# Attention over a paged cache: where the softmax's inverse row sums are multiplied in

**Trace summary.** The page is one execution under the profiler, slowest core; times in us unless marked ns, Lnnn a source line. Parts: engine busy times, 40 slices in busy tenths (PEclk is TensorE's granted clock), DMA queues, the critical chain, the costliest instruction groups (busy, mean ns, idle before and its releaser), DMA issues.

```text
span 176.1 us, 3050 instructions; the slowest of 8 cores (174.3 to 176.1 us)
## 1 busy us (share of the span) xinstructions
PE 161.6 (92%) x999; PEld 137.9 (78%) x999; DVE 149.4 (85%) x319; ACT 123.4 (70%) x328; POOL 139.6 (79%) x151
## 2 busy tenths in 40 slices
PE   6999399698699799999999999999999999999992
PEld 2468388586577698888998899889987998997891
DVE  3736198997999989999999999999999996788741
ACT  2227179578868486879797879787978785786550
POOL 6860058869999899999999999999999999994050
PEclk9999969999999999999999999999999999999999
DMA  2799958999969226538999455505002400150001
GB/s 59 212 233 289 318 150 233 295 314 338 371 187 330 81 30 269 182 118 229 250 319 309 121 208 164 197 13 225 4 0 32 208 6 0 15 223 0 4 0 60
DMA packets 12517, 29.03 MB, mean 165 GB/s; under 512 B 852, under 2 KB 5206, under 8 KB 11478
## 3 DMA queue, kind: packets, MB, share of 16 engines
q1 hardware_dynamic: 10704, 22.55, 40.4%
q0 software_dynamic: 1792, 6.29, 12.1%
q10 hardware_dynamic: 6, 0.00, 0.0%
HBM read 27.53 MB, written 1.31 MB: 164 GB/s over the span
## 4 chain that ended last, share of the span: by engine, by line
PE 43%; DVE 34%; DMA 11%; issue 5%; POOL 3%; ACT 2%; DVEq 0%; POOLq 0%
DMA w_raw<-qkv_w_t 7%; DVE probs L864 5%; DVE pT_lo L876 5%; DVE w_lo L846 4%; DVE w_lo L840 4%; DVE wo_lo L851 4%; DMA probs<-adapter_w_t,adapter_at 3%; PE ps_late L1179 3%; PE ps_scores L1163 3%; PE ps_early L1217 3%; PE ps_late L1181 3%; PE ps_late L1180 3%; DVE kT_lo L942 3%; PE ps_early L1244 3%; PE ps_out L1284 3%
## 5 line engine op out<-in xcount | busy, mean ns | idle before, releaser
L420 POOL TENSOR_SCALAR probs<-probs,row_inv 128x640 f32<-128x640 f32 x32 | 36.5, 1143 | 2.2 <-DVE row_inv L872 2.0
L593 ACT ACTIVATE probs<-probs,lowest 128x640 f32<-128x640 f32 x32 | 26.6, 833 | 10.3 <-DVE lowest L864 10.3
L1179 PE MATMUL ps_late<-w_lo,yT_hi 128*128 128x256 f32 x88 | 26.0, 296 | 2.7 <-DVE w_lo L840 2.2
L864 DVE CUSTOM_DVE_ANT_0 probs<-ps_scores,mask,rstd 128x640 f32<-128x640 f32 x28 | 24.5, 875 | 3.8 <-PE ps_scores L1163 2.8
L414 POOL TENSOR_TENSOR wo_lo<-wo_raw,wo_hi 128x512 fp32r<-128x512 f32 x16 | 20.7, 1302 | 8.7 <-ACT wo_hi L588 8.7
L1180 PE MATMUL ps_late<-w_hi,yT_hi 128*128 128x256 f32 x88 | 24.9, 283 | 0.0
L1181 PE MATMUL ps_late<-w_hi,yT_lo 128*128 128x256 f32 x88 | 24.8, 282 | 0.0
L570 ACT ACTIVATE w_hi<-w_raw 128x512 fp32r<-128x512 f32 (+1 forms) x36 | 18.7, 584 | 4.1 <-DMA w_raw<-qkv_w_t 4.1
L840 DVE TENSOR_TENSOR w_lo<-w_raw,w_hi 128x512 fp32r<-128x512 f32 (+1 forms) x24 | 17.8, 787 | 3.7 <-ACT w_hi L570 3.7
L588 ACT ACTIVATE wo_hi<-wo_raw 128x512 fp32r<-128x512 f32 x32 | 19.0, 632 | 2.8 <-PE ps_out L1288 2.8
L851 DVE TENSOR_TENSOR wo_lo<-wo_raw,wo_hi 128x512 fp32r<-128x512 f32 x16 | 19.7, 1242 | 1.2 <-ACT wo_hi L588 1.2
(11 more groups left out here) (177 smaller groups left out, 475.8 us busy)
## 6 DMA issues: line engine op xcount, KB each, us to landing
wo_raw<-out_w_t SPq DMA_DIRECT2D x8, 1024.0 KB, 6.0
w_raw<-qkv_w_t SPq DMA_DIRECT2D x7, 1024.0 KB, 11.1
w_raw<-qkv_w_t SPq DMA_DIRECT2D x8, 512.0 KB, 9.2
w_raw<-qkv_w_t POOLq DMA_DIRECT2D x2, 512.0 KB, 8.5
kt_turned<-kt_raw SPq DMA_DIRECT2D x1, 1024.0 KB, 4.6
probs<-x_t SPq DMA_DIRECT2D x1, 256.0 KB, 4.0
out<-out_sb SPq DMA_DIRECT2D x2, 128.0 KB, 1.8
kv_raw<-kv_cache,kv_at POOLq DMA_INDIRECT x8, 8.9
```

The costliest lines, as they stand in the source:

```text
L420: pool.tensor_scalar(row, row, row_inv[:, n % 2, h:h + 1], 1.0, ALU.mult, ALU.mult).then_inc(normed, 1)
L593: act.activation(row, row, ACT.Exp, bias=lowest[:, n % 2, h:h + 1], scale=-1.0, accum_out=row_sum[:, n % 2, h:h + 1]).then_inc(exp_done, 1)
L864: dve.tensor_tensor_reduce(probs[:, s, h, :].rearrange("p (j k) -> p j k", j=2), score_banks(n, h)[:, :, 0:KHALF], mask[:, :].rearrange("p ...
L1179: pe.matmul(psum, yT_hi[:, c, :], w_lo[:, c, columns], start=(c == 0), stop=False)
```

**Timings so far.**

| what | before |
|---|---|
| time, median of 3 runs (lowest to highest) | 177.36 us (176.86 to 177.64) |
| profiled execution, span of its slowest core (all cores) | 176.1 us (174.3 to 176.1) |
| busy: TensorE, VectorE, ScalarE, GpSimd | 161.6, 149.4, 123.4, 139.6 us |
| GpSimd on the normalisation (L420) | 36.5 us in 32 instructions |
| chain that ended last: TensorE, VectorE, DMA, GpSimd | 43%, 34%, 11%, 3% |
| DMA | 29.03 MB, mean 165 GB/s |

**Reference program.**

```python
x = x + einsum('bij,bkj->bik', x, weight[adapter_ids])          # y
q, k, v = y @ Wq.T, y @ Wk.T, y @ Wv.T                          # 32, 8, 8 heads of 128
q, k = rope(rmsnorm(q, q_norm_w)), rope(rmsnorm(k, k_norm_w))
scores = einsum('bqhd,bkhd->bhqk', q, [cached k, k]) * SCALE    # 640 keys, masked
probs = softmax(scores)
o = einsum('bhqk,bkhd->bqhd', probs, [cached v, v])
out = y + o @ Wo.T
```

**Modification.** The probabilities stay unnormalised. VectorE inverts a group's four row sums in one instruction, into a 32-column tile, and turns this by 32 x 32 blocks, so that the inverses stand in rows. Four transfers store the rows to DRAM, and a fifth one spreads the 512 numbers to all partitions (`inv_all`). VectorE multiplies the values' result out of PSUM with them into `o_scaled`; ScalarE takes the high part and, but for the last group, GpSimd the low part from there. One of VectorE's two `wo_low` pieces of a step moves to GpSimd, except for the last group.

```diff
 # sync: transfers
+            def store_inverses(n):
+                sp.wait_ge(inv_done, n + 1)
+                row = inv_rows[n].rearrange("(h q) -> h q", h=QPG)
+                for b in range(P // SQUARE):
+                    sp.dma_start(row[:, b * SQUARE:(b + 1) * SQUARE], inv_turned[b * SQUARE:b * SQUARE + QPG, n % 2, :]
+                                 ).then_inc(inv_stored, 16)
+            def spread_inverses(n):
+                sp.wait_ge(inv_stored, 16 * (P // SQUARE) * (n + 1))
+                if n >= 1:
+                    sp.wait_ge(scaled, n)
+                sp.dma_start(inv_all[:, :], inv_rows[n].partition_broadcast(P)).then_inc(inv_loaded, 16)
...
-            for g in range(3, GROUPS + 3):
-                if g - 3 >= 2:
+            for g in range(3, GROUPS + 4):
+                n = g - 4
+                if n >= 0:
+                    store_inverses(n)
+                    spread_inverses(n)
+                if 2 <= g - 3 < GROUPS:
                     load_wo(g - 3)
 # gpsimd
-            def normalise(n, h):
-                pool.wait_ge(inv_done, QPG * n + h + 1)
-                row = probs[:, n % 2, h, :]
-                pool.tensor_scalar(row, row, row_inv[:, n % 2, h:h + 1], 1.0, ALU.mult, ALU.mult).then_inc(normed, 1)
+            def outputs_low(p):
+                pool.wait_ge(oT_hi_done, O_PIECES * (p + 1))
+                low, high = (oT[:, :, :].rearrange("p h s -> p (h s)") for oT in (oT_lo, oT_hi))
+                pool.tensor_tensor(low, o_scaled, high.bitcast(F32), ALU.subtract).then_inc(oT_lo_done, 1)
...
                 if cur:
                     cached_v_low(n)
-                    normalise(n, 2)
-                    normalise(n, 3)
+                if prev:
+                    outputs_low(p)
 # scalar, outputs_high
-                    act.wait_ge(pv_done, KC * (p + 1) + (KC * half if p == LAST else 0))
+                    act.wait_ge(scaled, p + 1 + (half if p == LAST else 0))
                     act.activation(oT_hi[:, half * HPO:(half + 1) * HPO, :].rearrange("p h s -> p (h s)"),
-                                   pv_bank(p, half)[0], ACT.Copy).then_inc(oT_hi_done, 1)
+                                   o_scaled[:, half * HPO * SEQ:(half + 1) * HPO * SEQ], ACT.Copy).then_inc(oT_hi_done, 1)
 # vector
-            def invert(n, h):
-                dve.wait_ge(exp_done, QPG * n + h + 1)
+            def invert(n):
+                dve.wait_ge(exp_done, QPG * (n + 1))
                 s = n % 2
-                dve.reciprocal(row_inv[:, s, h:h + 1], row_sum[:, s, h:h + 1]).then_inc(inv_done, 1)
+                dve.reciprocal(row_inv[:, s, 0:QPG], row_sum[:, s, :]).then_inc(inverted, 1)
+                dve.wait_ge(inverted, n + 2)
+                dve.transpose(inv_turned[:, s, :], row_inv[:, s, :]).then_inc(inv_done, 1)
+            def scale_outputs(p, half=None):
+                bank_pv, columns = pv_bank(p, half)
+                dve.wait_ge(inv_loaded, 16 * (p + 1))
+                dve.wait_ge(pv_done, KC * (p + 1) + (KC * half if p == LAST else 0))
+                if p >= 1:
+                    dve.wait_ge(oT_lo_done, p)
+                dve.tensor_tensor(o_scaled[:, columns], bank_pv, inv_all[:, columns], ALU.mult).then_inc(scaled, 1)
...
                 if cur:
                     shift(n, 3)
                 if prev:
-                    outputs_low(p)
+                    scale_outputs(p)
                 if nxt and m > 0:
                     keys_low(m)
...
                 if cur:
-                    invert(n, 3)
+                    invert(n)
 # tensor
-                    pe.wait_ge(normed, QPG * (p + 1))
+                    pe.wait_ge(exp_done, QPG * (p + 1))
...
-                        pe.wait_ge(oT_lo_done, p)
+                        pe.wait_ge(scaled, p)
...
-WO_DVE = 2
+WO_DVE, WO_DVE_LAST = 1, 2
```

More of the change, by code:

```diff
@@ L137, in turn_bank, with wo_dve, wo_pool_before @@
             return ps_turn[c % 2]
+        def wo_dve(p):
+            return WO_DVE_LAST if p == LAST else WO_DVE
+        def wo_pool_before(p):
+            return (QPG - WO_DVE) * p
         def wq_pieces(g):
@@ L190, in adapter_paged_attention @@
         oT_lo = sb("oT_lo", [P, QPG, SEQ], F32R)
+        inv_all = sb("inv_all", [P, QPG * SEQ])
+        o_scaled = yT[:, :, :].rearrange("p c s -> p (c s)")
         term_a = sb("term_a", [P, QPG + 1, DIM])
@@ L210, in adapter_paged_attention @@
         row_sum = sb("row_sum", [P, 2, QPG])
-        row_inv = sb("row_inv", [P, 2, QPG])
+        row_inv = sb("row_inv", [P, 2, SQUARE])
+        inv_turned = sb("inv_turned", [P, 2, SQUARE])
         ints_sb = sb("ints_sb", [P, CC + 2], I32)
@@ L225, in adapter_paged_attention @@
         other_w = sb("other_w", [P, 2, DIM])
+        inv_rows = nc.dram_tensor("inv_rows", [GROUPS, QPG * SEQ], F32, kind="Internal").ap()
         ps_scores = bank("ps_scores", (P, 2, 512))
@@ L306, in adapter_paged_attention @@
         inv_done = sem("inv_done")
-        normed = sem("normed")
+        inverted = sem("inverted")
+        inv_stored = sem("inv_stored")
+        inv_loaded = sem("inv_loaded")
+        scaled = sem("scaled")
         p_turned = sem("p_turned")
@@ L477, in first_scores @@
                 inverse_rms_k(1)
-                normalise(0, 0)
                 rope_sum_k(1)
-                normalise(0, 1)
                 rope_sum_q(1, 0)
@@ L484, in first_scores @@
                 inverse_rms_q(1)
-                normalise(0, 2)
-                normalise(0, 3)
                 gather_kv(1, range(3, CC))
@@ L496, in last_scores @@
                     wo_low(LAST - 1, h)
-                for h in range(QPG):
-                    normalise(LAST, h)
+                outputs_low(LAST - 1)
             def last_values():
-                for h in range(WO_DVE, QPG):
+                for h in range(WO_DVE_LAST, QPG):
                     wo_low(LAST, h)
@@ L516, in step @@
                     gather_kt(n, 0)
-                if cur:
-                    normalise(n, 0)
                 if nxt:
@@ L524, in step @@
                         gather_kt(n, 1 + h - WO_DVE)
-                if cur:
-                    normalise(n, 1)
                 if nxt and m > 0:
@@ L790, in _ @@
             dve.memset(ones_row[:, :], 1.0).then_inc(ones_made, 1)
+            dve.memset(row_inv[:, :, :], 0.0).then_inc(inverted, 1)
             dve.wait_ge(ints_loaded, 16)
@@ L877, in probs_low, with last_outputs_low @@
                                   ).then_inc(pT_lo_done, 1)
[L879 to L885, removed]
+            def scale_outputs(p, half=None):
[5 more added lines that the diff above has]
+                dve.tensor_tensor(o_scaled[:, columns], bank_pv, inv_all[:, columns], ALU.mult).then_inc(scaled, 1)
+            def last_outputs_low(half):
+                dve.wait_ge(oT_hi_done, O_PIECES * LAST + half + 1)
+                _, columns = pv_bank(LAST, half)
+                low, high = (oT[:, :, :].rearrange("p h s -> p (h s)")[:, columns] for oT in (oT_lo, oT_hi))
+                dve.tensor_tensor(low, o_scaled[:, columns], high.bitcast(F32), ALU.subtract).then_inc(oT_lo_done, 1)
             def rope_q(m, j):
@@ L958, in first_scores @@
                     wq_low(1, c)
-                invert(0, 0)
                 shift(0, 1)
@@ L962, in first_scores @@
                 rope_k(1)
-                invert(0, 1)
                 shift(0, 2)
@@ L967, in first_scores @@
                 rope_q(1, 1)
-                invert(0, 2)
                 keys_low(1)
@@ L971, in first_scores @@
                 wkv_low(2, 0)
-                invert(0, 3)
                 wkv_low(2, 1)
+                invert(0)
             def first_rotations():
@@ L997, in last_scores @@
                 shift(LAST, 2)
-                invert(LAST, 0)
                 probs_low(p, 2)
-                invert(LAST, 1)
                 shift(LAST, 3)
-                invert(LAST, 2)
                 probs_low(p, 3)
-                invert(LAST, 3)
                 probs_low(p, 4)
+                invert(LAST)
                 for h in range(WO_DVE):
                     wo_low(p, h)
-                outputs_low(p)
+                scale_outputs(p)
             def last_values():
@@ L1012, in last_values @@
                     probs_low(LAST, c)
-                for h in range(WO_DVE):
+                for h in range(WO_DVE_LAST):
                     wo_low(LAST, h)
-                outputs_low(LAST)
+                scale_outputs(LAST, 0)
+                scale_outputs(LAST, 1)
+                for half in range(O_PIECES):
+                    last_outputs_low(half)
                 dve.wait_ge(y_kept, 1)
@@ L1044, in step @@
                     wo_low(p, 0)
-                if cur:
-                    invert(n, 0)
                 if nxt and m > 0:
@@ L1058, in step @@
                 if cur:
-                    invert(n, 1)
-                if cur:
                     shift(n, 2)
@@ L1063, in step @@
```

(10 more changed lines are left out.)

**Predicted.** TensorE was taken to bound the kernel from about 60 us on. +6 us for the later project_out, about 0 at the end and about -2 in the first steps sum to +4: 177.4 becomes 181.0 us, 8 times in 10 between 176.5 and 185.

**Effect.** New time over old: 1.067, so slower.

The changed kernel takes 189.14 us (median of 4 runs, 188.28 to 190.43) against 177.5 us, a ratio of 1.067 with a 95% interval of 1.063 to 1.072. 181.0 us had been forecast, with 185 as the upper bound. The profiled execution spans 187.7 us on its slowest core. In some executions of these kernels the cores of one die, or of both, show a lower granted clock and the time is some per cent longer; times and ratios here are of the others, and of such an execution only a core with the full clock is read.

A forecast was written before the change was run, and what follows sets the result against it.

The forecast's parts named there:

- the new place: Multiplication between last values product and project_out: net of the allowance about +1.0 us in each of steps 1 to 6, +6.
- TensorE bounds the kernel from 60 us on: Between 60 and 152 us TensorE waits 0.9 us in all; freeing VectorE and GpSimd alone pays little, 0.8 us a step allowed.
- project_out starts 1.9 us later: After a group's last values product, shift, multiplication and half an oT_hi copy come first; project_out starts near 133.1 instead of 131.20.
- the allowance: 0.8 us a step granted for VectorE's and GpSimd's relief, more than the 0.2 us that TensorE shows free.
- The stores and the spread have most of a step to land and should cost nothing.: The transfers of the inverses, in each step: most of a step to land, cost nothing.
- The first steps gain about 2 us: A normalisation in GpSimd's chain to the next queries goes in step 0: 1.4 us, with a freer step 1 about -2.
- At the end the halves are scaled while TensorE multiplies, about 0.: At the kernel's end the halves are scaled while TensorE still multiplies: cost about 0.
- The way to the other side: VectorE and GpSimd really pace the steps; less work and waiting gives back 1.5 us a step: about 174 us; faster 0.2.

**Why the forecast had the direction right and the size wrong.**

The change made the kernel 6.7% slower, 177.5 to 189.1 us, where 181 us had been forecast. The main cause is the multiplication's new place between the values product and the output projection. With the inverses' transfers gone (a constant tile in their place) the kernel still took 184.4 us; with `oT_hi` taken straight from PSUM again, all transfers still running, it took 175.8 us. Those 8.7 us are the multiplication, the ScalarE copy behind it and GpSimd's new subtraction. The transfers' late landing adds 5.4 us (a ratio to the kernel before of 1.067 with them and 1.037 without). Against them stand 3.0 us that the removal of the normalisations is worth (the kernel before without them took 174.9 us); the regrouping of the weights and the transfers as traffic come to 0.9 us (174.9 against 175.8), which is hardly more than the noise.

The forecast added up 6 us for the new place, nothing for the transfers and 2 us of gain in the first steps. Against 8.7, 5.4 and 3.0 us measured, the transfers are the largest miss. The direction was right for the reason given, the new place.

Point by point:

- *TensorE bounds the kernel from 60 us on, and work taken off GpSimd and VectorE pays little.* Right, and truer than it was priced. The forecast allowed 0.8 us a step for the relief, four times what TensorE's free time showed. With the normalisations simply left out, the fifth and sixth step stayed at 17.7 us (17.65 and 17.60 before). With VectorE's lighter work as well, no link and nobody waiting for the transfers, they took 17.4 us. The relief was worth 0.2 us a step.
- *project_out starts 1.9 us later, the shift standing ahead of the multiplication.* Right: from the last values product to project_out it went from 1.04 to 2.78 us, 1.7 us more, and the fifth and sixth step grew by 1.8 us, the second and fourth by 0.2 and 0.9. Netted with the allowance it was entered as 1.0 us a step, 6 us in all; it measured 8.7 us. This term was 2.7 us too small.
- *The stores and the spread have most of a step to land and should cost nothing.* This step failed: put at nothing, they cost 5.4 us. They have the time only where the queue and the DMA engines are free. In the third step the sync engine stood in another transfer's wait, then issued the weights, and sent the stores 2.7 us after they were ready; behind 1 MB of keys and 1.5 MB of weights they took 8.1 us to land, where the next group's took 2.2. The spread landed 17 us after the inverses were ready. In the first step, with the DMA engines nearly full (267 GB/s), stores and spread took 18.4 us. VectorE stood still for them 5.4 us, TensorE idled 4.4 and 3.9 us, and behind each gap the granted clock fell to 0.57 for 4 us and cost another 1.6 us. With the keys' trip moved behind them in the queue, the third step's stores landed in 2.2 us and its wait was the 1.55 us of the other steps, though the keys then came late and that kernel took 192.2 us. Four of the eight cores paid in both steps and span 186.4 to 187.7 us; the two on which the spread was never late span 180.9 and 181.4 us, as they do without transfers.
- *The first steps gain about 2 us.* Nearly right: without the normalisations the kernel before gained 3.0 us, all of it before the third step, and the changed kernel starts its first step 2.8 us earlier.
- *At the end the halves are scaled while TensorE multiplies, about 0.* Nearly right: from the last group's first scores to the end it took 0.5 us more.
- *The way to the other side, VectorE and GpSimd really pacing the steps,* is refuted by the same run without normalisations: 1.7% faster, and nothing in the steady steps.

What the forecast also did not see is how much of the cost of the new place (the link from the values product to the output projection) was order. With scaling ahead of the last shift alone, the wait ahead of project_out shrank from 1.55 to 0.51 us, but the next first shift came 1.4 us late behind two `w_lo` pieces, and the kernel gained only 2.4 us. With these two pieces moved behind that shift as well, and no transfers, the kernel took 176.9 us instead of 184.4 (0.998 against 1.037 of the kernel before, 6.9 us): VectorE's order gives back all but 1 to 2 us of the link. Not tried are the complete kernel with that order and a queue in which the stores stand behind nothing, each of the two reorderings alone without transfers, and the moved `w_lo` pieces in a kernel without the link, where they might gain something too.

**What to carry to other kernels.**

Price an added instruction between two products of the busiest engine at its full length times the number of steps, with all that stands ahead of it in its own engine's order, and net it against relief elsewhere only where a wait for that relief is to be seen. A small transfer on which the next result hangs is as late as the queue it shares: read what its issuing engine waits for ahead of it, and what was issued just before, not its size. Two gaps of about 4 us cost twice here, since the clock fell behind them.

**What the runs showed of the hardware.**

- Four stores of 0.5 KB, issued 1.3 us long, landed 2.2 us after the first issue in a free queue, 8.1 us behind 1 MB of keys and 1.5 MB of weights, and 11.4 us in a stretch that moved 267 GB/s. The 256 KB spread took 3.0 to 6.9 us.
- The Trainium skill, "DMA: Bandwidth & Descriptors", section "Anatomy of one DMA", puts a fixed 2 us on a transfer by GpSimd's path, most of it the wait until the last byte is confirmed. The free case here, on the sync engine's queue, is close to that, the loaded ones are four to five times as long.
- Two VectorE `w_lo` pieces took 1.27 us beside GpSimd's normalisation, and beside GpSimd's subtractions 2.35 us in the changed kernel and 3.34 us with the multiplication ahead of the shift. Less work on GpSimd did not mean less contention: it reached its subtractions at the moment VectorE did its own.
